# The end of a batch of the convolution: an accumulating transfer into the output, one tile per frame

## What was changed

x_mid and mid are gone. The mixing phase writes its sums to the rows of out. POOL finishes one tile in each of steps 2 to 9, by the multiply alone, into a scaled buffer of 8 tiles, and after each fourth tile issues a transfer of 1 MB that adds scaled to the rows of out in DRAM. The last batch is finished by POOL (its four tiles) and DVE (its four).

```diff
--- before.py
+++ after.py
@@ -1163,7 +1163,7 @@
             turn_hot(B - 1, NT - 1)
 
 
-def convolution_phase(nc, chosen, feat_rows, x_mid, conv_w, conv_b, gamma, beta, out):
+def convolution_phase(nc, chosen, feat_rows, conv_w, conv_b, gamma, beta, out):
 
 
 
@@ -1229,8 +1229,7 @@
         rstd = sb("rstd", [P, 2, BANKS])
         bent = sb("bent", [P, 2, 2, C])
         total = sb("total", [P, 2, NT, C])
-        scaled = sb("scaled", [P, 2, C])
-        mid = sb("mid", [P, NT, C])
+        scaled = sb("scaled", [P, NT, C])
         bank = psum("bank", [P, 2, BANKS, C])
 
         consts = sem("consts")
@@ -1260,10 +1259,9 @@
         bent_done = sem("bent_done")
         dve_added = sem("dve_added")
         pool_added = sem("pool_added")
-        mid_loaded = sem("mid_loaded")
         gained = sem("gained")
-        finished = sem("finished")
-        stored = sem("stored")
+        last_gained = sem("last_gained")
+        out_added = [sem("out_added0"), sem("out_added1")]
         block = ctx.enter_context(nc.Block())
 
         def adds_until(v):
@@ -1300,7 +1298,6 @@
             sp.wait_ge(tap_done, 2)
             load_features(row_of_frame(2), 0)
             for v in range(STEPS):
-                b, f = v // TO, v % TO
                 if v + 3 < STEPS:
                     sp.wait_ge(tap_done, 2 * v + 4)
                     load_features(row_of_frame(v + 3), (v + 1) % 2)
@@ -1308,21 +1305,6 @@
                     for g in range(2):
                         sp.wait_ge(conv_done, NT * v + BANKS * g + BANKS)
                         load_window(row_of_frame(v + 2), v % 2, g)
-                if f == 8 and b > 0:
-                    sp.wait_ge(finished, NT * b)
-                    sp.dma_start(out[b * N - N:b * N, :].rearrange("(t p) c -> p t c", p=P), mid[:]
-                                 ).then_inc(stored, 16)
-                if f == TO - 2:
-                    if b > 0:
-                        sp.wait_ge(stored, b * 16)
-                    sp.dma_start(mid[:], x_mid[b * N:b * N + N, :].rearrange("(t p) c -> p t c", p=P)
-                                 ).then_inc(mid_loaded, 16)
-            for g in range(2):
-                rows = slice(B * N - N + g * HALF, B * N - N + (g + 1) * HALF)
-                sp.wait_ge(finished, NT * (B - 1) + BANKS * (g + 1))
-                sp.dma_start(out[rows, :].rearrange("(t p) c -> p t c", p=P),
-                             mid[:, g * BANKS:(g + 1) * BANKS, :]).then_inc(stored, 16)
-            sp.wait_ge(stored, (B + 1) * 16)
 
         @block.gpsimd
         def _(pool):
@@ -1353,15 +1335,29 @@
                     pool.wait_ge(pool_added, adds_until(v - 1) - 4 + POOL_AT[g, j])
                 pool.tensor_tensor(row, row, bent[:, g, j - 1, :], ALU.add).then_inc(pool_added, 1)
 
+            def rows_of(b, g):
+                return out[b * N + g * HALF:b * N + (g + 1) * HALF, :].rearrange("(t p) c -> p t c", p=P)
+
+            def add_to_output(b, g):
+
+                pool.dma_start(rows_of(b, g), scaled[:, g * BANKS:(g + 1) * BANKS, :], accum_op=ALU.add
+                               ).then_inc(out_added[g], 16)
+
             def finish(b, t):
                 pool.wait_ge(dve_added, adds_until(b * TO + TO - 1))
                 pool.wait_ge(pool_added, adds_until(b * TO + TO - 1))
-                if NT * b + t > 1:
-                    pool.wait_ge(finished, NT * b + t - 1)
-                pool.tensor_tensor(scaled[:, t % 2, :], total[:, b % 2, t, :], gain[:], ALU.mult).then_inc(gained, 1)
-                pool.wait_ge(gained, NT * b + t + 1)
-                pool.wait_ge(mid_loaded, 16 * b + 16)
-                pool.tensor_tensor(mid[:, t, :], mid[:, t, :], scaled[:, t % 2, :], ALU.add).then_inc(finished, 1)
+                if b > 0:
+                    pool.wait_ge(out_added[t // BANKS], 16 * b)
+                pool.tensor_tensor(scaled[:, t, :], total[:, b % 2, t, :], gain[:], ALU.mult).then_inc(gained, 1)
+                if t % BANKS == BANKS - 1:
+                    pool.wait_ge(gained, NT * b + t + 1)
+                    add_to_output(b, t // BANKS)
+
+            def finish_last(g, j):
+                pool.wait_ge(pool_added, adds_until(STEPS - 2) + POOL_AT[g, j])
+                pool.wait_ge(out_added[g], 16 * (B - 1))
+                pool.tensor_tensor(scaled[:, g * BANKS + j, :], total[:, (B - 1) % 2, g * BANKS + j, :], gain[:],
+                                   ALU.mult).then_inc(gained, 1)
 
             for w in range(2):
                 for c in range(2):
@@ -1375,9 +1371,16 @@
                 if v + 2 < STEPS:
                     low(v + 2, v % 2, 1)
                 add(v, 1, 1)
-                if v >= TO and 2 <= v % TO < 6:
-                    for t in (2 * (v % TO) - 4, 2 * (v % TO) - 3):
-                        finish(v // TO - 1, t)
+                if v >= TO and 2 <= v % TO < 2 + NT:
+                    finish(v // TO - 1, v % TO - 2)
+            for g, j in ((0, 1), (0, 2), (1, 2), (1, 1)):
+                finish_last(g, j)
+            for g in range(2):
+                pool.wait_ge(gained, NT * (B - 1) + 2 * g + 2)
+                pool.wait_ge(last_gained, 2 * g + 2)
+                add_to_output(B - 1, g)
+            for g in range(2):
+                pool.wait_ge(out_added[g], 16 * B)
 
         @block.scalar
         def _(act):
@@ -1574,15 +1577,19 @@
                     fill(v + 2, v % 2, 0)
                 levels(v, 1)
             inverse(STEPS - 1, 1)
+
+            def finish_last(g, j):
+                dve.wait_ge(dve_added, adds_until(STEPS - 2) + DVE_AT[g, j])
+                dve.wait_ge(out_added[g], 16 * (B - 1))
+                dve.tensor_tensor(scaled[:, g * BANKS + j, :], total[:, (B - 1) % 2, g * BANKS + j, :], gain[:],
+                                  ALU.mult).then_inc(last_gained, 1)
+
+            for j in BY_DVE:
+                finish_last(0, j)
             for j in BY_DVE:
                 add(STEPS - 1, 1, j)
-            dve.wait_ge(pool_added, 4 * (TO - 1) * B)
-            for t in range(NT):
-                dve.wait_ge(dve_added, 4 * (TO - 1) * B)
-                dve.tensor_tensor(total[:, 1, t, :], total[:, 1, t, :], gain[:], ALU.mult).then_inc(gained, 1)
-                dve.wait_ge(gained, NT * (B - 1) + t + 1)
-                dve.wait_ge(mid_loaded, 16 * B)
-                dve.tensor_tensor(mid[:, t, :], mid[:, t, :], total[:, 1, t, :], ALU.add).then_inc(finished, 1)
+            for j in BY_DVE:
+                finish_last(1, j)
 
         @block.tensor
         def _(pe):
...
```

More of the change, by code:

```diff
@@ L1672, in build @@
     attended = scratch("attended", (G, N, D))
-    x_mid = scratch("x_mid", (B * N, C))
     feat_rows = scratch("feat_rows", (B * N, C))
@@ L1677, in build @@
     attention_phase(nc, qk_hi, qk_lo, v_split, attended)
-    mixing_phase(nc, x, attended, w_out, b_out, gn_gamma, gn_beta, diagonal(w_mix), x_mid, feat_rows, chosen)
-    convolution_phase(nc, chosen, feat_rows, x_mid, conv_w, conv_b, ln_gamma, ln_beta, out)
+    mixing_phase(nc, x, attended, w_out, b_out, gn_gamma, gn_beta, diagonal(w_mix), out, feat_rows, chosen)
+    convolution_phase(nc, chosen, feat_rows, conv_w, conv_b, ln_gamma, ln_beta, out)
 _INS = ["x", "L0_conv_w_qkv", "L0_conv_w_out", "L0_conv_b_out", "L0_conv_gamma", "L0_conv_beta", "L1_conv_W",
```

## What the kernel has to compute

```python
    x = x + _L0_conv_ref(_gn(x), ...)          # "mid" in the kernel
    # layer 1, inside _L1_conv_ref:
    #   top_A = argmax over the 32 tokens of a frame; top_feat = local_feat[b, frame, top_A]
    #   y   = conv(top_feat, conv_w) + conv_b                  # 32 frames -> 26
    #   ln  = (y - mean) * rsqrt(var + 1e-5) * ln_gamma + ln_beta
    #   act = where(ln >= 0, ln, 0.01 * ln)
    #   out = mean(act, over the 26 frames)
    x = x + _L1_conv_ref(_gn(x), ...)
```

## Baseline

| what | value |
|---|---|
| median of 3 runs | 5534.51 us (5526.76 to 5541.01) |
| the profiled execution | 5535.87 us, span 5534.1 us, mean granted clock 0.95 |
| busy over the span | PE 4918.6 (89%), DVE 4475.2 (81%), ACT 3606.5 (65%), POOL 2436.8 (44%) us |
| DMA over the span | 684.72 MB, mean 124 GB/s |
| POOL L1354, adds into total, x800 | 1127.8 us, mean 1420 ns; idle before them 246.5 us, ended by ACT L1420 |
| POOL L1344, low parts, x416 | 688.1 us, mean 1654 ns |
| load of mid from x_mid, x8, 2 MB | 11.2 us to landing |
| store of mid to out, x7, 2 MB; x2, 1 MB | 8.6 us; 4.3 us to landing |

### Profiler output for the unedited kernel

The page is one execution under the profiler, slowest core; times in us unless marked ns, Lnnn a source line. Parts: engine busy times, 40 slices in busy tenths (PEclk is TensorE's granted clock), DMA queues, the critical chain, the costliest instruction groups (busy, mean ns, idle before and its releaser), DMA issues. The chain is left out here.

```text
span 5534.1 us, 75548 instructions
## 1 busy us (share of the span) xinstructions
PE 4918.6 (89%) x23936; PEld 3698.1 (67%) x23936; DVE 4475.2 (81%) x7803; ACT 3606.5 (65%) x7666; POOL 2436.8 (44%) x1540
## 2 busy tenths in 40 slices
PE   7999899999999996767777779898989989998987
PEld 6888788888888884555555545555555555555655
DVE  4333588888888885677767789999999999999998
ACT  3333577777777773333222258888888888788877
POOL 1000000000000002343344358888888888879897
PEclk9999999999999998888888889999999999999999
DMA  5665433333333332233222234444444444444443
GB/s 188 208 213 196 129 91 92 92 92 91 88 89 86 90 92 93 95 105 104 91 91 91 91 122 135 139 142 139 145 143 139 146 136 150 132 145 136 147 133 121
DMA packets 471612, 684.72 MB, mean 124 GB/s; under 512 B 99889, under 2 KB 230961, under 8 KB 471218
## 3 DMA queue, kind: packets, MB, share of 16 engines
q1 hardware_dynamic: 471218, 679.89, 39.5%
HBM read 478.43 MB, written 201.33 MB: 123 GB/s over the span
## 5 line engine op out<-in xcount | busy, mean ns | idle before, releaser
L1616 PE MATMUL p_bank<-p_g_h,p_win 128*128 128x512 f32 (+1 forms) x3328 | 1453.9, 437 | 152.3 <-POOL p_g_l L1344 77.7
L1616 PE MATMUL p_bank<-p_g_l,p_win 128*128 128x512 f32 (+1 forms) x3328 | 1347.3, 405 | 0.0
L1354 POOL TENSOR_TENSOR p_total<-p_total,p_bent 128x512 f32<-128x512 f32 x800 | 1127.8, 1420 | 246.5 <-ACT p_bent L1420 246.5
L1616 PEld LDWEIGHTS p_bank<-p_g_h,p_win 128*128 128x128 f32 (+1 forms) x3328 | 649.3, 195 | 520.8 <-issue 263.1
L605 DVE TENSOR_REDUCE p_nmax<-p_score 128x1 f32<-128x1024 f32 x512 | 627.2, 1225 | 165.8 <-PE p_score L484 165.7
L572 ACT ACTIVATE p_e_h<-p_turned 128x512 fp32r<-128x512 f32 x1024 | 556.7, 597 | 290.2 <-PE p_turned L496 290.0
L1344 POOL TENSOR_TENSOR p_g_l<-p_full,p_g_h 128x512 fp32r<-128x512 f32 (+1 forms) x416 | 688.1, 1654 | 102.0 <-ACT p_g_h L1387 87.6
L1616 PEld LDWEIGHTS p_bank<-p_g_l,p_win 128*128 128x128 f32 (+1 forms) x3328 | 653.7, 196 | 106.8
L855 POOL MEMSET p_ident<- 128x128 f32 x1 | 0.2, 205 | 1525.6 <-POOLq L362 1525.6
L612 DVE TENSOR_TENSOR p_e_l<-p_turned,p_e_h 128x512 fp32r<-128x512 f32 x1024 | 656.0, 682 | 11.1 <-ACT p_e_h L572 2.1
L562 ACT ACTIVATE p_expd<-p_score,p_nmax 128x1024 f32<-128x1024 f32 x512 | 574.3, 1122 | 11.0 <-DVE p_nmax L605 11.0
(11 more groups left out here) (196 smaller groups left out, 8501.8 us busy)
## 6 DMA issues: line engine op xcount, KB each, us to landing
p_win<-chosen SPq DMA_DIRECT2D x416, 256.0 KB, 2.8
p_win<-chosen SPq DMA_DIRECT2D x416, 192.0 KB, 3.1
p_f_win<-feat_rows SPq DMA_DIRECT2D x208, 256.0 KB, 3.7
p_f_win<-feat_rows SPq DMA_DIRECT2D x208, 192.0 KB, 4.1
p_x_tok<-in_x SPq DMA_DIRECT2D x16, 2048.0 KB, 10.8
qk_hi<-p_qk_out SPq DMA_DIRECT2D x64, 512.0 KB, 2.7
qk_lo<-p_qk_out SPq DMA_DIRECT2D x64, 512.0 KB, 3.6
v_split<-p_v_out SPq DMA_DIRECT2D x64, 512.0 KB, 3.2
```

Source lines behind the costliest of these rows:

```text
L1354: pool.tensor_tensor(row, row, bent[:, g, j - 1, :], ALU.add).then_inc(pool_added, 1)
L1616: ins = pe.matmul(bank[:, g, j, :], win[rows, v % 2, c, t * P:(t + 1) * P], gg[rows, v % 2, c, :], start=c == 0 and part == 0, stop=c == 1 ...
```

## Timing with the edit

The kernel needs nearly the same time, 0.23% more.

The changed kernel took 5544.97 us (median of 13 runs, 5539.42 to 5554.57) against 5534.51 us before: a ratio of 1.0023, 95% interval 1.0015 to 1.0030. It is slightly slower, where 66 us less had been forecast.

A forecast was written before the change was run, and what follows sets the result against it. DVE and PE were taken to bound the plain 10.40 us step, POOL the finishing steps. Removing 112 us of finishing cost and returning 7 x 6.6 = 46 gave 66 us less: 5468 us, range 5435 to 5505.

The forecast's parts named there:

- finishing cost 16 us a batch: In the loop, six steps around finishing took 78.46 us against 62.4 at the plain pace; seven times, 112 us to save.
- the multiply would cost 0.5 us a step: In eight finishing steps, POOL's remaining multiply fits its idle time but slows DVE by 0.5 us each, 4 us a batch.
- the amount of POOL's work alone: Rival in the follow-up runs: in the finishing steps, POOL's total time beyond its slack sets the step; no chance given.
- the theory: Follow-up runs: DVE's and POOL's SBUF operations exclude each other, the second waits; later, which engine comes first sets step length.
- each accumulating transfer would cost the loop 1.3 us: In the loop, POOL issues two accumulating transfers, each priced as one POOL operation, 1.3 us: 2.6 us more a batch.
- The way that was named for a slower kernel: Accumulating issues hold POOL for whole transfers: 14 holds, 120 us, plus 28 of multiplies, about 5570 us; slower had 0.05.
- the tail would be about even: After the last batch, four POOL multiplies (some 5.5 us), two issues and an accumulating megabyte replace 5.4 and 15.5 us.
- That last term: At the kernel's end, the accumulating megabyte may take longer than the plain one; no size given.

## Afterwards

### Why the prediction was wrong

The main cause: taking one of POOL's two finishing operations away and spreading the other over eight steps saved what it should, and the one multiply left in each of the eight steps cost it all again, through DVE and, behind it, TensorE's clock. With the multiply left out and the transfers kept, the kernel took 5424.24 us, 121 us less than the changed kernel's 5544.97; a batch went from 286.8 to 270.0 us. In the kernel before, POOL was the limit of the finishing steps (busy 14.67 of 14.83 us). In the changed kernel it is busy 10.90 of 13.96, and the limit is DVE, several of whose operations wait until POOL's have ended; TensorE waits for DVE in turn.

- That finishing cost 16 us a batch, because POOL was full in four steps, was right: a batch of 286.6 us falls to 270.0 when the finishing work on POOL is gone.
- That the multiply would cost 0.5 us a step is the step that failed. It cost 16.8 us over eight steps, 2.1 each. The price had been scaled from the steps before, where DVE was busy 8.4 us more for what was put at 26 us of POOL's work (24.2 in the trace, which leaves the rate at 0.5). But there POOL was the limit and DVE had time to wait; and the waits don't grow with POOL's work. In a plain step POOL idles 1.4 us just while DVE's mean (0.16 us) and most of its first fill (0.75) run. The multiply takes this time, the mean takes 0.70 and the fill 1.82, and, thrown out of step, the second fill starts 0.06 us behind a POOL operation (0.72 becomes 1.77) and the last tap 0.10 us behind another (1.01 becomes 1.79): 3.4 us in one step. The next step adds no wait of DVE to those of a plain one and still takes up to 11.5 us instead of 10.4: TensorE had stood idle for 1.8 us, waiting for DVE, and then its granted clock was 0.50 (1.2 instead of 2.4 GHz) for 6.8 us. Summed over a batch DVE's waits are 14.1 us of the 16.8. Idle time of POOL was read as free, when it was the time in which DVE ran undisturbed, and the clock was no term of the sum. The Trainium skill, SBUF — State Buffer, section Who interferes with whom, has the rule: a DVE instruction with two inputs in SBUF contends with a GpSimd instruction that reads SBUF, and it is the issue order that decides who blocks. The trace agrees, with 0.75 and 1.82 us for one and the same fill. The mean is no such instruction, with one input of 2 columns, and waited as well.
- That the amount of POOL's work alone doesn't set the time is shown from two sides. The kernel before with one tile a step has two POOL operations more than a plain step, and its steps are 11.9 us, shorter than the changed kernel's mean of 12.5 (100.1 us for eight) with one; it took 5501.80 us, 0.55% less than before. POOL is full in its steps (11.79 of 11.87 us), and the granted clock stays at 1.00 in them. And the changed kernel with one wait added, so that a low part can't start just ahead of the fill, took 5528.07 us. That the order of the engines' operations sets it is how their starts and ends read, and is less well shown: all six trial kernels missed the range that the theory gave, four of them by about 17 us or more; two landed where the amount of POOL's work put them; and moving the multiply within the step changed the pattern and not the sum (5546.88 us).
- That each accumulating transfer would cost the loop 1.3 us was too much. Its issue does hold POOL 1.3 us, but without the multiply the steps that have one are 10.4 us like the others, and DVE's mean and fill run through the issue at their normal 0.16 and 0.75. The way that was named for a slower kernel, POOL held for the whole transfer, didn't happen.
- That the tail would be about even was wrong: from DVE's last mean to the end it grew from 41.0 to 47.4 us (47.4 to 48.2 in all kernels that accumulate, 40.9 and 41.0 in the two that don't). POOL's last adds end 0.9 us later, since DVE's multiplies run against them; then four POOL multiplies and two issues take 8.4 us, where DVE's multiplies and adds took 10.7; and the last megabyte ends the span 12.8 us behind its issue, where the plain store ended it 4.7 us behind the last add. That last term, which the prediction named and didn't price, is the one that counts. This tail, and 3.4 us in the loop, make up 9.8 of the loss of 10.5 us.

### What to carry to other kernels

Where DVE and POOL both work on data in SBUF, look at what DVE does in POOL's idle time before calling it free, and count an added POOL operation by the DVE operations that it will meet. Then look at the granted clock of the steps behind them: a wait of DVE that leaves TensorE idle can be paid a second time there. Finer POOL operations are no remedy: cutting the multiply into eight pieces took POOL 2.80 us a tile instead of 1.28 and made the kernel 54 us slower. An accumulating transfer cost nothing in the middle of the kernel where the issue fell into POOL's idle time, and is dear at its end, where a plain store behind an add on an idle engine lands sooner.

### What the runs showed of the hardware

- DVE can be kept waiting over several POOL operations. Fills and taps of 4.9 to 6.6 us, where a fill took 0.72 and a tap 0.68 at best, came up 29 times in the kernel with the multiply in eight pieces, 14 times in the one with two tiles a step and in the one with the multiply moved, 7 times in the one with the added wait, once in the changed kernel, and never in the kernel before, in it with one tile a step, or with the multiply left out. In the eight-piece kernel one fill of 5.64 us ended only behind four POOL operations in a row, though it had begun 0.08 us ahead of the first of them. The section of the Trainium skill named above has the first issuer hold the shared pair of ports for the whole instruction, where it speaks of DVE's two-port modes; that fill waited over four of them. When DVE gets in between two and when it doesn't stays open: in the changed kernel a tap did get in between two adds (3836.21, 3.42 us for both).
- All 36 such waits outside the eight-piece kernel began 0.1 to 2.2 us behind the start of a transfer's issue by POOL, with POOL's next operations following without a gap. In the kernel with the multiply left out 14 such issues were followed by none. Of the 29 in the eight-piece kernel 27 came without an issue near. What the issue has to do with it was not tested.
- A memset by POOL, which only writes SBUF, held DVE's operation on 2 columns, a plain multiply by a constant, for 2.92 us instead of 0.16; beside the multiply it took 0.70. DVE's adds that read one input from PSUM took 0.65 to 0.69 us beside the same POOL operations.
- An accumulating transfer of 1 MB into DRAM took 12.9 us from issue to landing in the changed kernel (median of 16), a plain store of 1 MB 4.3 in the kernel before, and its issue took POOL 1.3 us in most cases and up to 1.80.
